# An output bias moved from a GpSimd addition into the TensorE accumulation of the output projection

### Which function is being tuned?

```python
def attn(x, wq, wkv, wo, bo):              # x already layer-normed
    q = x @ wq
    k, v = jnp.split(x @ wkv, 2, axis=-1)
    # 16 heads of 64, windows of 128 with the window before, causal mask
    attn = jax.nn.softmax(sim, axis=-1)
    out = jnp.einsum('bwij,bwjd->bwid', attn, vw)
    return out @ wo + bo

x = x + attn(layernorm(x), wq, wkv, wo, bo)
x = x + fp4_linear(silu(fp4_linear(h, w_gate)) * fp4_linear(h, w_up), w_down)   # h = layernorm(x)
```

### What does the change do?

`bo` is loaded at the very start, by SyncE's queue, instead of after the weights by GpSimd's. A new function splits it on VectorE into three bf16 parts whose sum is `bo` exactly, and lays them into rows 0, 1 and 2 of a bf16 tile that is zero in all other rows. Each group of the output projection begins with one more matmul (128 x 128 ones times that tile, 512 columns), so that PSUM holds the product plus `bo`. GpSimd's addition is gone, and VectorE's addition waits for the load of `x` alone.

```diff
+    t_bo = sp.dma(lambda e: e.dma_start(
+        out=c.f(B_BO, [[1, DM]]), in_=bass.AP(d["bo"].tensor, 0, [[0, 128], [1, DM]])), s_c[2])
     t_wv[0] = load_wv(0)
...
-    t_bo = pool.dma(lambda e: e.dma_start(
-        out=c.f(B_BO, [[1, DM]]), in_=bass.AP(d["bo"].tensor, 0, [[0, 128], [1, DM]])), s_c[2])
     t_wo_w = load_w(A_WO, d["wo"], 0, DM, DM, s_c[3])
...
+    dve.step(lambda e: e.memset(c.b(A_ONE, [[1, 128]]), 1.0))
...
-    def group(lhs, rhs, after):
+    def group(lhs, rhs, after, row=None):
...
         def fn(e):
+            if row is not None:
+                e.matmul(c.p(col, [[1, 512]]), c.b(A_ONE, [[1, 128]]), c.b(row, [[1, 512]]),
+                         start=True, stop=False)
             for k in range(8):
                 ins = e.matmul(c.p(col, [[1, 512]]), lhs(k), rhs(k),
-                               start=(k == 0), stop=(k == 7))
+                               start=(k == 0 and row is None), stop=(k == 7))
...
-                               [t_wo_w] + [t_aot[(cc * 8 + k, t // 2)] for k in range(8)])
+                               [t_wo_w] + [t_bo_set] + [t_aot[(cc * 8 + k, t // 2)] for k in range(8)], A_BO + half * 512)
...
-            out=xr, in0=xr, in1=c.p(col, [[1, 512]]), op=ALU.add), [t_xb[T], tok])
+            out=xr, in0=xr, in1=c.p(col, [[1, 512]]), op=ALU.add), [t_xr[T], tok])
...
-    def add_bo(T):
-        xr = c.f(B_XR + (T % 2) * DM, [[1, DM]])
-        t_xb[T] = pool.step(lambda e: e.tensor_tensor(
-            out=xr, in0=xr, in1=c.f(B_BO, [[1, DM]]), op=ALU.add), [t_bo, t_xr[T]])
...
+    def split_bo():
...
+        tok = dve.step(lambda e: e.tensor_copy(
+            out=c.f(PICK, [[1, 3]]), in_=bass.AP(c.ident, 0, [[W, 128], [1, 3]])), [t_ident])
+        tok = dve.step(lambda e: e.tensor_copy(out=high, in_=bo), [t_bo, tok])
+        tok = dve.step(lambda e: e.tensor_tensor(
+            out=left, in0=bo, in1=high, op=ALU.subtract), [tok])
+        tok = dve.step(lambda e: e.tensor_copy(out=mid, in_=left), [tok])
+        tok = dve.step(lambda e: e.tensor_tensor(
+            out=last, in0=left, in1=mid, op=ALU.subtract), [tok])
+        tok = dve.step(lambda e: e.tensor_scalar(
+            out=out, in0=high, scalar1=pick(0), scalar2=None, op0=ALU.mult), [tok])
+        tok = dve.step(lambda e: e.scalar_tensor_tensor(
+            out=out, in0=mid, scalar=pick(1), in1=out, op0=ALU.mult, op1=ALU.add), [tok])
+        return dve.step(lambda e: e.scalar_tensor_tensor(
+            out=out, in0=last, scalar=pick(2), in1=out, op0=ALU.mult, op1=ALU.add), [tok])
...
         turn_x_pe(T)
         if T < 2:
             load_x(T + 4)
+    t_bo_set = split_bo()
     for T in range(4):
         proj_v(T, 0)()
...
             load_xr(T)
-            add_bo(T)
         upto(1.0)
     fill(2.0)
     for T in range(n_tiles - 4, n_tiles):
         load_xr(T)
-        add_bo(T)
         for half in range(2):
             proj_o(T, half)
```

More of the change, by code:

```diff
@@ L44 @@
 A_ZK = A_WOUT + 2 * 512
-A_END = A_ZK + 128
+A_BO = A_ZK + 128
+A_ONE = A_BO + 1024
+A_END = A_ONE + 128
 WGQ = 0
@@ L69 @@
 EXPO = RS + 8
-OV = EXPO + 8
+PICK = EXPO + 8
+OV = PICK + 4
 B_XL = OV
@@ L329, in attention @@
     t_sim, t_max, t_exp, t_pt, t_av, t_norm, t_aot = {}, {}, {}, {}, {}, {}, {}
-    t_xr, t_xb, t_res, t_x1, t_wo = {}, {}, {}, {}, {}
+    t_xr, t_res, t_x1, t_wo = {}, {}, {}, {}
     def xl(T, at=0):
@@ L624, in turn_ao, with pick @@
             in_=c.b(A_AO + s * 256, [[1, 256]])), s_aot[s], [free, t_norm[(n, hf)]])
+    def split_bo():
+        bo = c.f(B_BO, [[1, DM]])
+        left, last = c.f(Q_V, [[1, DM]]), c.f(Q_W, [[1, DM]])
+        high, mid = c.b(A_P, [[1, DM]]), c.b(A_P + DM, [[1, DM]])
+        out = c.b(A_BO, [[1, DM]])
+        def pick(i):
+            return c.f(PICK + i, [[1, 1]])
+        tok = dve.step(lambda e: e.tensor_copy(
[12 more added lines that the diff above has]
+            out=out, in0=last, scalar=pick(2), in1=out, op0=ALU.mult, op1=ALU.add), [tok])
     jobs = []
```

### What did one profiled run look like?

One profiled execution on the slowest core, in us unless ns is written; L12 is line 12 of the kernel. 1 busy time (PEld: TensorE's weight loads), 2 busy tenths in 40 slices (PEclk: granted clock), 3 DMA queues, 4 the chain that ended last, 5 costly groups with the idle time before them and its releaser, 6 DMA issues.

```text
span 3331.5 us, 53061 instructions; the slowest of 8 cores (3320.3 to 3331.5 us)
## 1 busy us (share of the span) xinstructions
PE 2984.4 (90%) x16413; PEld 1407.5 (42%) x16736; DVE 2787.0 (84%) x4992; ACT 1535.0 (46%) x3018; POOL 1190.0 (36%) x1912
## 2 busy tenths in 40 slices
PE   2888888888899998438999999999999999999997
PEld 1333443344444444114444444444444444444443
DVE  1888888888888889239999999999999999999984
ACT  3666665566666664124343433433333443343331
POOL 2123222222223232214444444444444444444431
PEclk7899999999999999769999999999999999999998
DMA  9689888888888987765333333333333333333322
GB/s 175 146 194 197 203 189 189 190 197 195 198 204 200 205 198 171 175 128 127 88 93 93 93 90 87 88 93 93 93 87 93 87 90 93 93 93 87 88 77 71
DMA packets 818805, 445.59 MB, mean 134 GB/s; under 512 B 736352, under 2 KB 747616, under 8 KB 818528
## 3 DMA queue, kind: packets, MB, share of 16 engines
q1 hardware_dynamic: 782112, 348.83, 47.9%
q0 software_dynamic: 36416, 93.34, 9.2%
HBM read 186.19 MB, written 84.41 MB: 81 GB/s over the span
## 4 chain that ended last, share of the span: by engine, by line
PE 65%; DVE 11%; DMA 7%; SPq 7%; issue 5%; ACT 3%; POOL 2%; POOLq 0%; ACTq 0%; DVEq 0%
PE ps L914 35%; PE ps L928 18%; PE ps L440 10%; DMA bfar<-bfar 5%; DVE far L558 2%; ACT bfar L566 2%; DVE far L259 1%; SPq L622 1%; SPq L574 1%; DVE far L495 1%; DVE bfar L273 1%; SPq L859 1%; DVE far L246 1%; SPq L861 1%; DVE bfar L613 1%
## 5 line engine op out<-in xcount | busy, mean ns | idle before, releaser
L914 PE MATMUL ps<-bfar 128*128 128x512 bf16 x6016 | 1250.8, 362 | 102.3 <-DMA bfar<-bfar 90.0
L440 PE MATMUL ps<-bfar 128*128 128x512 bf16 x3949 | 978.8, 389 | 156.0 <-ACT bfar L457 76.4
L914 PEld LDWEIGHTS ps<-bfar 128*128 128x128 bf16 x6144 | 602.1, 98 | 729.0 <-issue 103.9
L1037 POOL TENSOR_TENSOR bfar<-bfar,far 128x512 bf16<-128x512 bf16 (+1 forms) x512 | 503.2, 1002 | 955.7 <-DVE far L1020 952.0
L928 PE MATMUL ps<-bfar 128*128 128x512 bf16 x2768 | 646.0, 380 | 8.4 <-DVE far L1052 5.9
L440 PEld LDWEIGHTS ps<-bfar 128*128 128x128 bf16 x4096 | 386.4, 99 | 552.9 <-issue 198.4
L952 ACT ACTIVATE far<-ps 128x512 f32<-128x512 f32 (+1 forms) x384 | 214.0, 557 | 848.8 <-PE ps L914 828.7
L566 ACT ACTIVATE bfar<-ps,far 128x256 bf16<-128x256 f32 x1024 | 423.2, 478 | 341.6 <-DVE far L558 341.2
L928 PEld LDWEIGHTS ps<-bfar 128*128 128x128 bf16 x2816 | 276.0, 98 | 327.2 <-issue 10.1
L969 ACT ACTIVATE far<-far 128x512 f32<-128x512 f32 (+1 forms) x512 | 289.8, 599 | 267.4 <-DVE far L1020 267.4
L993 DVE TENSOR_REDUCE far<-far 128x32 f32<-128x512 f32 (+1 forms) x512 | 308.3, 642 | 68.7 <-ACT far L959 68.7
(11 more groups left out here) (68 smaller groups left out, 2618.6 us busy)
## 6 DMA issues: line engine op xcount, KB each, us to landing
far<-x SPq DMA_DIRECT2D x128, 512.0 KB, 5.0
far<-x1s SPq DMA_DIRECT2D x128, 512.0 KB, 3.7
x1s<-far POOLq DMA_DIRECT2D x64, 512.0 KB, 3.9
out<-far POOLq DMA_DIRECT2D x64, 512.0 KB, 3.0
far<-wgate SPq DMA_DIRECT2D x44, 256.0 KB, 3.7
far<-wup SPq DMA_DIRECT2D x44, 256.0 KB, 4.0
bfar<-bfar SPq DMA_TRANSPOSE x700, 3.9
far<-wdown SPq DMA_DIRECT2D x40, 256.0 KB, 3.7
```

What stands on the lines that cost most here:

```text
L440: ins = e.matmul(c.p(col, [[1, 512]]), lhs(k), rhs(k), start=(k == 0), stop=(k == 7))
L914: ins = e.matmul(c.p(col, [[1, nw]]), c.b(xo + k * 128, [[1, 128]]), c.b(woff + k * FI + ns, [[1, nw]]), start=(k == 0), stop=(k == 7))
L1037: done_q[sl] = pool.step(lambda e, i=i, dst=dst, psc=psc, pb=pb: e.tensor_tensor(out=c.b(dst, [[16, pb], [1, 16]]), in0=c.b(F_R + i * 512, ...
```

### What were the times without the change?

| what | us |
|---|---|
| time before, median of 3 runs (lowest to highest) | 3341.05 (3340.89 to 3342.73) |
| the profiled execution's own time | 3333.16 |
| span of its slowest core (all 8: 3320.3 to 3331.5) | 3331.5 |
| TensorE matmul busy | 2984.4 (90%) |
| VectorE busy | 2787.0 (84%) |
| ScalarE busy | 1535.0 (46%) |
| GpSimd busy | 1190.0 (36%) |
| of that, the addition of `bo` to `x` (64 times, mean 2411 ns) | 154.3 |
| attention's last store of `x1` is issued at | 1385.5 |

### What was predicted before the run?

Attention was taken as bound by no engine alone, with VectorE's hold-ups delaying most chains. The terms, -65 + 15 - 5 + 3 = -52 us, gave about 3289 us, 8 times in 10 between 3245 and 3325 us.

### What happened to the run time?

The kernel now needs 0.51% less time.

The changed kernel took 3326.68 us (median of 4 runs, 3321.8 to 3399.81), beside 3341.89 us of the kernel before (also a median of 4). The ratio is 0.9949, with a 95% interval of 0.9933 to 0.9965: faster by 0.5%, some 17 us (12 to 22), a third of the 52 us forecast. The median lies just beyond the slow end, 3325 us, of the range.

The account below looks back on a forecast made before the run.

Parts of the forecast that it names:

- The hold-up per addition: In the main loop, each GpSimd addition holds VectorE up by about 2.17 us, up to 60 times: at most 130 us.
- The share of hold-ups that reaches the end: In the main loop, half of VectorE's at most 130 us of hold-ups, 65 us, is gained; the rest is waiting anyway.
- The matmuls: In the output projection, 128 added matmuls of at most 0.24 us, 30 us in all on TensorE; half counted, 15 us.
- The rival of the prediction: In attention, TensorE sets the pace, nothing is gained, all 30 us are paid: about 3370 us; slower had chance 0.06.
- The last tiles and the head: Last four tiles: two GpSimd additions leave the chain, 5 us gained; head: bo's split and earlier load cost 3 us.

### Why was the prediction wrong?

The forecast was a gain of 52 us: 65 us from VectorE no longer held up by GpSimd's additions, 5 us from the last tiles, less 15 us for 128 added matmuls and 3 us for the head. The kernel gained 17 us of 3341.9 (ratio 0.9949). The main cause: the 65 us were 22. The additions had held VectorE up for 62 us per core, not for 130, and only a third of that had lengthened the main loop; where the rest went, VectorE now waits. The cost of the added matmuls came out about as forecast. In the main loop, in the mean of the cores, a kernel with neither the additions nor the added matmuls took 1219.7 us against 1241.8 before, which is the 22; the added matmuls cost 12 (to 1231.6 us), and 10 remain. With 7 us of the last tiles that makes the 17. These are stages of one execution of each kernel; the ratio's own interval is 12 to 22 us.

**The hold-up per addition was the step that failed.** One instruction that took 2.84 us instead of 0.67 was multiplied by 60 additions: 130 us. The trace before the change shows 57 to 68 us per core. Only VectorE instructions with two SBUF inputs, or of the kind TENSOR_SCALAR, were held up when they began while GpSimd added two SBUF tensors (316 of 322 were); reductions, reciprocals and anything with an input in PSUM ran through (0 of 431). Much of VectorE's stream in this stage is of the second sort. So on each core 43 to 47 instructions were held up beside the 60 additions, by 1.35 us in the mean and not by 2.17; the other additions passed beside a reduction of 1.21 us, say, or while VectorE waited. The Trainium skill, "SBUF — State Buffer", section "Who interferes with whom", says the same: a VectorE instruction with two SBUF inputs, or in a two-port mode, which `tensor_scalar` can enter, contends with a GpSimd instruction that reads SBUF, and the one that comes second waits for the whole of the other; `tensor_reduce` never contends on this chip. Here the trace agrees, with those counts.

**The share of hold-ups that reaches the end** was put at half; it was a third (22 of 62 us). With the additions gone and no matmuls added, VectorE's records covered 55 us less of the main loop and its idle time was 33 us more (205.0 against 172.4): more than half of the hold-ups had filled time in which VectorE would have waited anyway. What was held up was the rounding of the weights, a background job; the row maxima, which the forecast put on the path of the hold-ups, ran through (0 of 111) and could be late only by coming after it in VectorE's order. The share isn't a constant: in the changed kernel, hold-ups of about 40 us per core from an addition that nobody reads cost nothing measurable (up to 10 us could hide in the noise), 59 us from the real one cost 13 to 18 us in the main loop, and 120 us from two unread ones cost 56 to 65. So the first ones seem to fall into waiting time and the later ones to be paid for the most part. In the kernel with the two unread additions per tile nobody waits for them, ScalarE waited no longer for GpSimd's other results (38 us, 39 in the changed kernel), and VectorE waited 4 us for GpSimd's stores: there the price is the hold-up itself. That it is so for the real addition too is argued from this, not shown by itself.

**The matmuls** were put at half of 30 us. Each takes 0.22 us of TensorE's stream, 28 us in all, and taking them out again made the kernel about 12 us faster, give or take 9. That term was right as far as can be told. It may not simply add to the other: with the additions still there, the same matmuls cost 3 us in the main loop, which would mean that TensorE has time for them while VectorE is late; but the noise is as large as this difference. The rival of the prediction, that TensorE sets the pace and 30 us are paid for nothing gained, was wrong: the removed additions were worth 22 us, and the matmuls cost less than half of their length. VectorE's waits for TensorE in three places did rise, from 82 to 126 us in the middle 1000 us of attention, but to 114 of these without the added matmuls: these stand for the waiting that the hold-ups had filled, and the last 12 for the matmuls.

**The last tiles and the head** were small and close. From the row maxima of the last pair of heads to the feed-forward's first load it took 45.5 us before and 38.6 after, where 5 us of gain were forecast; with the additions put back everywhere but there it stayed at 38.4. The splitting of `bo` into its three parts ran in a gap of VectorE's and the head grew by 0.5 us in place of 3.

Left open: which of the chains between VectorE, ScalarE, TensorE and the transposes bounds the main loop when neither price is paid (1219.7 us); the exact size of the matmuls' 12 us, whose interval reaches from 3 to 21; and whether the two prices overlap.

### What carries over to other kernels?

When one engine holds another up, sum the excess over all instructions that meet it, by kind, before a change is priced: the worst one seen times the count gave twice the true sum here (130 us for 62). Then ask what the freed engine will wait for: here 33 of the 55 us freed became waiting. Moving a bias into the matmul accumulation is to be judged by what TensorE's added time costs after the change: here some 12 of 28 us.

### What did the runs show of the hardware?

While GpSimd added two float32 SBUF tensors, VectorE instructions with two SBUF inputs and TENSOR_SCALARs that began in that time stood still to its end (316 of 322), and the profile counts that as their busy time: in the kernel before, a TENSOR_SCALAR whose median is 0.17 us took 2.33 us.

```profile
728.06 2.35 POOL L510 TENSOR_TENSOR far<-far 128x1024 f32<-128x1024 f32 x1 [4.51 <-DMA far<-x]
...
728.12 2.33 DVE L234 TENSOR_SCALAR far<-far 128x32 f32<-128x32 f32 x1
```

So VectorE's busy share of 84% before was partly waiting. GpSimd's addition of 128 x 1024 float32 took 2.34 us with two different inputs, written over one of them, and 1.88 us with one tensor as both and its output in another; which of the two differences makes it faster is not shown. The second sort held VectorE up less (41 us per core for 60 of them, against 62).
